# Latent attention: the mask moved from TensorE to VectorE, one head's normalising from VectorE to GpSimd, and a copy moved forward on ScalarE

## The chip, the cores and the metric

The kernel runs on one core of one Trainium2 chip. A core has five engines that run their own instruction streams and wait for one another only at semaphores: TensorE (PE in the profile, PEld for its weight loads), VectorE (DVE), ScalarE (ACT), GpSimd (POOL) and SyncE, which here only issues transfers. The metric is the device time of the whole program in microseconds. All tensors of the changed part are fp32 or fp32r (fp32 rounded for TensorE); the softmax works in fp32.

## The reference, cut to what matters

The program computes two layers of attention and feed-forward on 16 sequences of 128 rows by 256 columns. The change lies in the attention of the second layer, a latent attention with 16 heads. Each sequence attends to a context of 128 keys; a row sees only the keys from 8 before its own segment number up to it:

```
q_nope = (q_c @ W_uq) ; q_rope = rope(q_c @ W_qr)
scores = (q_nope . k_nope + q_rope . k_rope) * scale
good   = (k_ids <= qs) & (k_ids >= qs - LOOKBACK)
scores = where(good, scores, -1e30)
attn   = softmax(scores)
out    = (attn @ v) @ W_o
```

## The kernel before

The second layer's attention is `phase_latent_attention`. Its 16 sequences lie in 4 groups of 4 (`GROUP`), its 16 heads in 8 pairs (`PAIRS`). One step handles one pair of heads for one group, so there are 32 steps; S = 8 it + i numbers them, `it` being the group and `i` the pair. Group 0 and group 3 are written out, groups 1 and 2 run in a hardware loop. Each engine's stream is written by hand in a function of its own (`pe_pass`, `act_pass`, `ve_pass`, `pool_pass`), and the order in these functions is the order of execution.

The parts of a step are spread over several steps of the loop. For pair S they are, in order of data:

- `pe_rot` and `pe_query` (L1672, L1679) project the queries two steps ahead, in pass S-2. VectorE multiplies them by the rotation tables (`ve_rot` L1788, `ve_cos` L1795) and GpSimd adds the two halves (`pool_sum` L1875, two additions a step into `q`).
- `pe_scores` (L1692) writes the scores of both heads into two PSUM banks `sc_ps`, four 128x128 fp32 products for each head, which the profile records as eight. One more product (L1694), the identity by `z.mask`, adds the mask (0 or -1e30) in PSUM.
- `ve_pass` takes the negated row maximum of each head out of PSUM (L1835, `nmax`). `act_exp` (L1761) computes four exponentials a head, from PSUM into `prob` in SBUF, and their row sums. `ve_rec` (L1806) inverts the sums.
- Head 0 is normalised by GpSimd (L1882), head 1 by VectorE (L1810, `ve_norm_odd`), both in `prob`.
- One step later `pe_turn` (L1706) transposes the two heads of `prob` through a single PSUM bank `pT_ps`, one after the other; `act_turn` (L1766) copies each to `pT` in SBUF, and the second transposition waits for the first copy. `pe_values` (L1723) multiplies by the values; its product shares a bank with that of `pe_rot`, so it waits for `rot_done` of VectorE. ScalarE and VectorE split it into a high and a low part (`c_hi` L1770, `c_lo` L1814).
- Two steps later `pe_out` projects it (12 products with 256 columns, of the helper at L929 to L931).

TensorE's order in one pass is: scores of S, turn of head 0 of S-1, `pe_rot` and `pe_query` head 0 of S+2, turn of head 1 of S-1, `pe_query` head 1 of S+2, values of S-1, out of S-2. At the first pair of a group VectorE also copies the group's values (L1820), at the second it adds the finished group to `X` (L1827, two additions), and in the last group it takes statistics for the next stage.

Of the kernel before, what the change touches and what calls it, by code (L numbers as in the profile page):

```python
# [5 lines left out]
F32 = mybir.dt.float32  # L6
# [1613 lines left out]
def phase_latent_attention(nc, e, z, qc_hi, qc_lo, fn):  # L1620
# [4 lines left out]
    with ExitStack() as ctx:  # L1625
# [3 lines left out]
        def sem(name):  # L1629
# [15 lines left out]
        scores_done, max_done, exp_done, rec_done, norm_even, norm_odd = (  # L1645
            sem(n) for n in ("scores_done", "max_done", "exp_done", "rec_done", "norm_even", "norm_odd"))
# [35 lines left out]
        def pe_scores(pe, it, i):  # L1682
            S = it * PAIRS + i
            for h in range(2):
                pe.wait_ge(q_sum, 2 * S + h + 1)
                if not known_before(it, i, 1):
                    pe.wait_ge(exp_done, GROUP * (2 * S - 1 + h))
                for b in range(GROUP):
# [3 lines left out]
                    pe.matmul(sc_ps[h][:, c], q[:, i % 2, h, c], z.key[:, h, at], start=(b == 0), stop=False,  # L1692
                              skip_group_check=True)
                pe.matmul(sc_ps[h][:].rearrange("p (b k) -> p b k", b=GROUP), e.ident_r[:],  # L1694
                          z.mask[:, ds(it * GROUP, GROUP)], start=False, stop=True, skip_group_check=True)\
                    .then_inc(scores_done, 1)
# [60 lines left out]
        def act_exp(act, it, i, h):  # L1757
            S = it * PAIRS + i
            act.wait_ge(max_done, 2 * S + h + 1)
            for b in range(GROUP):  # L1760
                act.activation(prob[:, i % 2, h, b], sc_ps[h][:, b * P:(b + 1) * P], ACT.Exp, bias=nmax[:, i % 2, h, b:b + 1],  # L1761
                               accum_out=sums[:, i % 2, h, b:b + 1]).then_inc(exp_done, 1)
# [9 lines left out]
        def act_pass(act, it, first=False, last=False):  # L1772
            for i in range(PAIRS):
                before = shifted(it, i, -1, first, last)
                act_exp(act, it, i, 0)
                if before:
                    act_turn(act, *before, 0)
# [30 lines left out]
        def ve_norm_odd(ve, it, i):  # L1808
            ve.wait_ge(rec_done, 2 * (it * PAIRS + i) + 2)
            ve.tensor_tensor(prob[:, i % 2, 1], prob[:, i % 2, 1], over_groups(rec[:, i % 2, 1]), ALU.mult).then_inc(norm_odd, 1)  # L1810
# [18 lines left out]
        def ve_pass(ve, it, first=False, last=False):  # L1829
            for i in range(PAIRS):  # L1830
                S = it * PAIRS + i
                before, ahead = shifted(it, i, -1, first, last), shifted(it, i, AHEAD, first, last)
                for h in range(2):
                    ve.wait_ge(scores_done, 2 * S + h + 1)
                    ve.tensor_reduce(nmax[:, i % 2, h], by_batch(sc_ps[h][:]), X_AXIS, ALU.max, negate=True).then_inc(max_done, 1)  # L1835
# [7 lines left out]
                ve_norm_odd(ve, it, i)  # L1843
# [18 lines left out]
        def pool_sum(pool, it, i, h):  # L1862
# [8 lines left out]
            elif not known_before(it, i, 1):  # L1871
                pool.wait_ge(q_sum, 2 * S)
                if not known_before(it, i, AHEAD):
                    pool.wait_ge(norm_even, S - AHEAD + 1)
            pool.tensor_tensor(q[rows, i % 2, h], q[rows, i % 2, h], rot[rows, :], ALU.add).then_inc(q_sum, 1)  # L1875

        def pool_pass(pool, it, first=False, last=False):
            for i in range(PAIRS):
# [3 lines left out]
                pool.tensor_tensor(prob[:, i % 2, 0], prob[:, i % 2, 0], over_groups(rec[:, i % 2, 0]), ALU.mult).then_inc(norm_even, 1)  # L1882
                if ahead:
# [743 lines left out]
```

## Time and profile before

| | us |
|---|---|
| median of 3 runs | 1598.66 (1595.14 to 1599.09) |
| the profiled execution | 1598.51 |
| its span, first to last instruction | 1596.6 |
| TensorE busy over the span | 1481.4 (93%) |
| VectorE, ScalarE, GpSimd busy | 864.9, 666.2, 640.5 |
| latent attention, first scores to the next stage's first product | 1116.77 to 1397.76 |

The span begins with the first instruction and all times in rows are counted from it. Busy time of an engine is the time in which an instruction of it ran; the durations of matmuls are modelled, and neighbours overlap, so that the distance between two starts, not the duration, says what a matmul takes of TensorE's time. What an engine waited for stands in brackets at the end of a row, with the line that released it.

### The profile page before, as it was taken

How to read it: one execution, taken by the hardware profiler on the slowest of the kernel's cores; microseconds unless marked ns; L12 is line 12 of the kernel's file. 1: busy time of each engine (PE TensorE's matmuls, PEld its weight loads, DVE VectorE, ACT ScalarE, POOL GpSimd, SP SyncE). 2: the span in 40 equal slices, each digit the busy share in tenths (PEclk: the TensorE clock that was granted, in tenths of full speed). 3: DMA queues.
4: the chain of work that ended last, by engine and by line, in shares of the span. 5: the costliest groups of instructions: out<-in, count | busy, mean ns of one | idle time of the engine just before them, and what ended most of it. 6: DMA issues, size and time to landing. Idle time of an engine off the chain costs nothing. (4 is left out here: it accounts for less than half of the span.)

```text
span 1596.6 us, 25831 instructions
## 1 busy us (share of the span) xinstructions
PE 1481.4 (93%) x9484; PEld 1316.7 (82%) x9484; DVE 864.9 (54%) x1643; ACT 666.2 (42%) x1912; POOL 640.5 (40%) x498
## 2 busy tenths in 40 slices
PE   3799999999999978999999999968999999869997
PEld 3689999989999867888888888855899999858886
DVE  7744433433346754543334344455666667578885
ACT  3565545444544443322222222234555555444442
POOL 5043421421335521473645545241544444225553
PEclk8899999999999987999999999979999999989998
DMA  6201010010000013223231321141000000000000
GB/s 217 103 1 59 21 54 1 1 54 1 1 1 1 2 36 75 61 81 96 70 104 61 114 60 63 42 136 54 1 1 1 1 0 1 1 1 10 14 14 17
DMA packets 30982, 65.19 MB, mean 41 GB/s; under 512 B 4964, under 2 KB 11428, under 8 KB 29352
## 3 DMA queue, kind: packets, MB, share of 16 engines
q1 hardware_dynamic: 29224, 61.16, 12.2%
q10 hardware_dynamic: 1664, 2.76, 0.6%
q8 instruction: 61, 1.00, 0.3%
q14 instruction: 33, 0.27, 0.1%
HBM read 61.66 MB, written 2.24 MB: 40 GB/s over the span
## 5 line engine op out<-in xcount | busy, mean ns | idle before, releaser
L1214 POOL TENSOR_TENSOR in_lo<-inner,in_hi 128x512 fp32r<-128x512 f32 x100 | 129.4, 1294 | 247.7 <-ACT in_hi L1156 247.7
L1189 DVE TENSOR_TENSOR gated<-m_bank,spread_cw 128x512 f32<-128x512 f32 x100 | 69.1, 691 | 217.6 <-ACT m_bank L1151 217.6
L1151 ACT ACTIVATE m_bank<-m_bank 128x512 f32<-128x512 f32 x100 | 58.1, 582 | 300.6 <-PE m_bank L931 300.4
L712 POOL TENSOR_TENSOR b_prob<-b_prob,b_rec 128x512 f32<-128x512 f32 x64 | 66.7, 1042 | 253.9 <-DVE b_rec L675 253.9
L929 PE MATMUL m_bank<-m_hT_hi,m_hi 128*128 128x512 f32 x400 | 161.4, 404 | 2.3 <-DVE gated L1189 2.3
L930 PE MATMUL m_bank<-m_hT_lo,m_hi 128*128 128x512 f32 x400 | 160.5, 401 | 0.0
L931 PE MATMUL m_bank<-m_hT_hi,m_lo 128*128 128x512 f32 x400 | 160.3, 401 | 0.0
L610 ACT ACTIVATE b_prob<-b_prob,b_nmax 128x128 f32<-128x128 f32 x256 | 99.2, 389 | 79.2 <-DVE b_nmax L669 79.2
L1761 ACT ACTIVATE t_prob<-t_bank,t_nmax 128x128 f32<-128x128 f32 x256 | 90.5, 369 | 90.6 <-DVE t_nmax L1835 90.6
L929 PE MATMUL m_bank<-m_hi,in_hi 128*128 128x256 f32 x400 | 112.4, 281 | 0.0
L929 PE MATMUL b_ring<-hT_hi,w_hi 128*128 128x512 f32 x256 | 107.2, 419 | 4.9 <-DVE ao_lo L642 2.6
L930 PE MATMUL m_bank<-m_lo,in_hi 128*128 128x256 f32 x400 | 111.6, 279 | 0.0
L931 PE MATMUL m_bank<-m_hi,in_lo 128*128 128x256 f32 x400 | 111.4, 279 | 0.0
L1875 POOL TENSOR_TENSOR t_q<-t_q,t_rot 64x512 f32<-64x512 f32 x64 | 88.7, 1386 | 43.6 <-DVE t_q L1795 37.2
L931 PE MATMUL b_ring<-hT_hi,w_lo 128*128 128x512 f32 x256 | 101.9, 398 | 0.0
L930 PE MATMUL b_ring<-hT_lo,w_hi 128*128 128x512 f32 x256 | 101.5, 396 | 0.0
L665 DVE TENSOR_TENSOR b_prob<-b_sc,causal 128x512 f32<-128x512 f32 x64 | 44.1, 691 | 101.5 <-PE b_sc L526 101.2
L931 PEld LDWEIGHTS m_bank<-m_hT_hi,m_lo 128*128 128x128 f32 x400 | 76.6, 192 | 18.8
L929 PEld LDWEIGHTS m_bank<-m_hT_hi,m_hi 128*128 128x128 f32 x400 | 76.7, 192 | 17.1 <-DVE gated L1189 2.7
L1882 POOL TENSOR_TENSOR t_prob<-t_prob,t_rec 128x512 f32<-128x512 f32 x32 | 33.3, 1041 | 138.9 <-DVE t_rec L1806 138.9
L930 PEld LDWEIGHTS m_bank<-m_hT_lo,m_hi 128*128 128x128 f32 x400 | 76.7, 192 | 13.8
L636 DVE COPY v<-b_ring 128x512 f32<-128x512 f32 x64 | 44.0, 691 | 80.3 <-PE b_ring L931 80.1
(320 smaller groups left out, 4414.6 us busy)
## 6 DMA issues: line engine op xcount, KB each, us to landing
spread_cw<-cw_rows SPq DMA_DIRECT2D x104, 128.0 KB, 2.9
w_raw<-in_w_attn SPq DMA_DIRECT2D x8, 1024.0 KB, 5.5
m_raw<-in_w_moe SPq DMA_DIRECT2D x20, 384.0 KB, 3.8
spread_cw<-cw_rows SPq DMA_DIRECT2D x16, 224.0 KB, 2.9
fw_raw<-in_w_ffn SPq DMA_DIRECT2D x1, 3072.0 KB, 10.4
spread_cw<-cw_rows SPq DMA_DIRECT2D x16, 192.0 KB, 2.8
spread_cw<-cw_rows SPq DMA_DIRECT2D x16, 160.0 KB, 2.7
X<-in_x SPq DMA_DIRECT2D x4, 512.0 KB, 12.4
```

Of the source, the lines that this page charges most:

```text
L610: act.activation(prob[:, h, b], prob[:, h, b], ACT.Exp, bias=nmax[:, j % 2, h, b:b + 1], accum_out=sums[:, j % 2, h, b:b + 1]).then_inc(ex ...
L636: ve.tensor_copy(v[:, j % 2, t:t + 2].rearrange("p t c -> p (t c)"), ring[u % RING][:]).then_inc(v_out, 1)
L665: ve.tensor_tensor(prob[:, h], sc_ps[h][:].rearrange("p (b m) -> p b m", b=GROUP), w.causal[:].unsqueeze(1).broadcast_to([P, GROUP, P]), A ...
L712: pool.tensor_tensor(prob[:, h], prob[:, h], over_groups(rec[:, j % 2, h]), ALU.mult).then_inc(norm_done, 1)
L929: pe.matmul(out, l_hi, r_hi, start=start, stop=False, skip_group_check=True)
L930: pe.matmul(out, l_hi, r_lo, start=False, stop=False, skip_group_check=True)
L931: return pe.matmul(out, l_lo, r_hi, start=False, stop=stop, skip_group_check=True)
L1151: act.activation(g_ps[i % 2][:], g_ps[i % 2][:], ACT.Silu).then_inc(silu_done, 1)
L1189: ve.tensor_tensor(gated[:, par], g_ps[par][:], spread_cw[:, j], ALU.mult).then_inc(gated_done, 1)
L1214: pool.tensor_tensor(in_lo[:, i % RING], inner[:, i % 2], in_hi[:, i % RING].bitcast(F32), ALU.subtract).then_inc(in_lod, 1)
L1761: act.activation(prob[:, i % 2, h, b], sc_ps[h][:, b * P:(b + 1) * P], ACT.Exp, bias=nmax[:, i % 2, h, b:b + 1], accum_out=sums[:, i % 2, ...
L1875: pool.tensor_tensor(q[rows, i % 2, h], q[rows, i % 2, h], rot[rows, :], ALU.add).then_inc(q_sum, 1)
```

## The change

The identity product with the mask goes. VectorE adds the mask itself (`ve_mask`): it reads a head's scores from PSUM and `z.mask` from SBUF, writes the sum to `prob` in SBUF, waits for that, and takes the maximum from `prob`. The exponentials then read and write `prob` in place. The next scores of a head wait for that addition (`masked`) and no longer for the exponentials. `ve_norm_odd` goes, and GpSimd normalises head 1 behind head 0 and ahead of its two query additions. On ScalarE the copy of the first turned head of S-1 stands ahead of the exponentials of head 0 of S instead of behind them.

```diff
--- before.py
+++ after.py
@@ -1642,8 +1642,8 @@
         c_ps = b_ps
 
         rot_proj, rot_done, q_proj, cos_done, q_sum = (sem(n) for n in ("rot_proj", "rot_done", "q_proj", "cos_done", "q_sum"))
-        scores_done, max_done, exp_done, rec_done, norm_even, norm_odd = (
-            sem(n) for n in ("scores_done", "max_done", "exp_done", "rec_done", "norm_even", "norm_odd"))
+        scores_done, masked, max_done, exp_done, rec_done, norm_even, norm_odd = (
+            sem(n) for n in ("scores_done", "masked", "max_done", "exp_done", "rec_done", "norm_even", "norm_odd"))
         pT_done, pT_out, pv_done, c_hid, c_lod, wo_done, added, val_in = (
             sem(n) for n in ("pT_done", "pT_out", "pv_done", "c_hid", "c_lod", "wo_done", "added", "val_in"))
 
@@ -1684,16 +1684,14 @@
             for h in range(2):
                 pe.wait_ge(q_sum, 2 * S + h + 1)
                 if not known_before(it, i, 1):
-                    pe.wait_ge(exp_done, GROUP * (2 * S - 1 + h))
+                    pe.wait_ge(masked, 2 * S - 1 + h)
                 for b in range(GROUP):
                     c = slice(b * P, (b + 1) * P)
                     keys = (it * GROUP + b) * P
                     at = slice(keys, keys + P) if isinstance(it, int) else ds(keys, P)
-                    pe.matmul(sc_ps[h][:, c], q[:, i % 2, h, c], z.key[:, h, at], start=(b == 0), stop=False,
-                              skip_group_check=True)
-                pe.matmul(sc_ps[h][:].rearrange("p (b k) -> p b k", b=GROUP), e.ident_r[:],
-                          z.mask[:, ds(it * GROUP, GROUP)], start=False, stop=True, skip_group_check=True)\
-                    .then_inc(scores_done, 1)
+                    mm = pe.matmul(sc_ps[h][:, c], q[:, i % 2, h, c], z.key[:, h, at], start=(b == 0), stop=(b == GROUP - 1),
+                                   skip_group_check=True)
+                mm.then_inc(scores_done, 1)
 
         def pe_turn(pe, it, i, h):
             S = it * PAIRS + i
@@ -1758,7 +1756,7 @@
             S = it * PAIRS + i
             act.wait_ge(max_done, 2 * S + h + 1)
             for b in range(GROUP):
-                act.activation(prob[:, i % 2, h, b], sc_ps[h][:, b * P:(b + 1) * P], ACT.Exp, bias=nmax[:, i % 2, h, b:b + 1],
+                act.activation(prob[:, i % 2, h, b], prob[:, i % 2, h, b], ACT.Exp, bias=nmax[:, i % 2, h, b:b + 1],
                                accum_out=sums[:, i % 2, h, b:b + 1]).then_inc(exp_done, 1)
 
         def act_turn(act, it, i, h):
@@ -1772,9 +1770,10 @@
         def act_pass(act, it, first=False, last=False):
             for i in range(PAIRS):
                 before = shifted(it, i, -1, first, last)
+                if before:
+                    act_turn(act, *before, 0)
                 act_exp(act, it, i, 0)
                 if before:
-                    act_turn(act, *before, 0)
                     act_turn(act, *before, 1)
                 act_exp(act, it, i, 1)
                 if before:
@@ -1805,9 +1804,17 @@
             ve.wait_ge(exp_done, GROUP * (2 * S + h + 1))
             ve.reciprocal(rec[:, i % 2, h], sums[:, i % 2, h]).then_inc(rec_done, 1)
 
-        def ve_norm_odd(ve, it, i):
-            ve.wait_ge(rec_done, 2 * (it * PAIRS + i) + 2)
-            ve.tensor_tensor(prob[:, i % 2, 1], prob[:, i % 2, 1], over_groups(rec[:, i % 2, 1]), ALU.mult).then_inc(norm_odd, 1)
+        def ve_mask(ve, it, i, h):
+
+
+            S = it * PAIRS + i
+            ve.wait_ge(scores_done, 2 * S + h + 1)
+            if not known_before(it, i, 2):
+                ve.wait_ge(pT_done, 2 * (S - 2) + h + 1)
+            ve.tensor_tensor(prob[:, i % 2, h], by_batch(sc_ps[h][:]), z.mask[:, ds(it * GROUP, GROUP)].bitcast(F32),
+                             ALU.add).then_inc(masked, 1)
+            ve.wait_ge(masked, 2 * S + h + 1)
+            ve.tensor_reduce(nmax[:, i % 2, h], prob[:, i % 2, h], X_AXIS, ALU.max, negate=True).then_inc(max_done, 1)
 
         def ve_values(ve, it, i):
             ve.wait_ge(c_hid, it * PAIRS + i + 1)
@@ -1831,8 +1838,7 @@
                 S = it * PAIRS + i
                 before, ahead = shifted(it, i, -1, first, last), shifted(it, i, AHEAD, first, last)
                 for h in range(2):
-                    ve.wait_ge(scores_done, 2 * S + h + 1)
-                    ve.tensor_reduce(nmax[:, i % 2, h], by_batch(sc_ps[h][:]), X_AXIS, ALU.max, negate=True).then_inc(max_done, 1)
+                    ve_mask(ve, it, i, h)
                 if ahead:
                     ve_rot(ve, *ahead)
                     ve_cos(ve, *ahead, 0)
@@ -1840,7 +1846,6 @@
                 if ahead:
                     ve_cos(ve, *ahead, 1)
                 ve_rec(ve, it, i, 1)
-                ve_norm_odd(ve, it, i)
                 if before:
                     ve_values(ve, *before)
                 if i == 0:
@@ -1871,7 +1876,7 @@
             elif not known_before(it, i, 1):
                 pool.wait_ge(q_sum, 2 * S)
                 if not known_before(it, i, AHEAD):
-                    pool.wait_ge(norm_even, S - AHEAD + 1)
+                    pool.wait_ge(norm_odd, S - AHEAD + 1)
             pool.tensor_tensor(q[rows, i % 2, h], q[rows, i % 2, h], rot[rows, :], ALU.add).then_inc(q_sum, 1)
 
         def pool_pass(pool, it, first=False, last=False):
@@ -1880,6 +1885,8 @@
                 ahead = shifted(it, i, AHEAD, first, last)
                 pool.wait_ge(rec_done, 2 * S + 1)
                 pool.tensor_tensor(prob[:, i % 2, 0], prob[:, i % 2, 0], over_groups(rec[:, i % 2, 0]), ALU.mult).then_inc(norm_even, 1)
+                pool.wait_ge(rec_done, 2 * S + 2)
+                pool.tensor_tensor(prob[:, i % 2, 1], prob[:, i % 2, 1], over_groups(rec[:, i % 2, 1]), ALU.mult).then_inc(norm_odd, 1)
                 if ahead:
                     pool_sum(pool, *ahead, 0)
                     pool_sum(pool, *ahead, 1)
```

On VectorE, one step in the first group before, from the maxima of S to the low part of S-1 (`t_bank` is PSUM, `t_nmax` the maximum, `t_q` the query, `t_rec` the inverted sum, `l_mask` the mask):

```order
L1835 TENSOR_REDUCE t_nmax<-t_bank 128x4 x2
L1788 TENSOR_TENSOR t_rot<-t_bank,l_tab 128x512
L1795 TENSOR_TENSOR t_q<-t_bank,l_tab 128x512
L1806 RECIPROCAL t_rec<-t_sums 128x4
L1795 TENSOR_TENSOR t_q<-t_bank,l_tab 128x512
L1806 RECIPROCAL t_rec<-t_sums 128x4
L1810 TENSOR_TENSOR t_prob<-t_prob,t_rec 128x512
L1814 TENSOR_TENSOR t_c_lo<-t_bank,t_c_hi 128x512
```

and the same step in the changed kernel:

```order
L1814 TENSOR_TENSOR t_prob<-t_bank,l_mask 128x512
L1817 TENSOR_REDUCE t_nmax<-t_prob 128x4
L1814 TENSOR_TENSOR t_prob<-t_bank,l_mask 128x512
L1817 TENSOR_REDUCE t_nmax<-t_prob 128x4
L1787 TENSOR_TENSOR t_rot<-t_bank,l_tab 128x512
L1794 TENSOR_TENSOR t_q<-t_bank,l_tab 128x512
L1805 RECIPROCAL t_rec<-t_sums 128x4
L1794 TENSOR_TENSOR t_q<-t_bank,l_tab 128x512
L1805 RECIPROCAL t_rec<-t_sums 128x4
L1821 TENSOR_TENSOR t_c_lo<-t_bank,t_c_hi 128x512
```

Two additions now stand ahead of the rotation product `t_rot`, and one multiplication less ahead of the low part `t_c_lo`.

On ScalarE, the same step before (`t_pT` is a turned head, `t_c_hi` the high part):

```order
L1761 ACTIVATE t_prob,t_sums<-t_bank,t_nmax 128x128 x4
L1766 ACTIVATE t_pT<-t_bank 128x512 x2
L1761 ACTIVATE t_prob,t_sums<-t_bank,t_nmax 128x128 x4
L1770 ACTIVATE t_c_hi<-t_bank 128x512
```

and in the changed kernel:

```order
L1764 ACTIVATE t_pT<-t_bank 128x512
L1759 ACTIVATE t_prob,t_sums<-t_prob,t_nmax 128x128 x4
L1764 ACTIVATE t_pT<-t_bank 128x512
L1759 ACTIVATE t_prob,t_sums<-t_prob,t_nmax 128x128 x4
L1768 ACTIVATE t_c_hi<-t_bank 128x512
```

The first copy now stands ahead of the first four exponentials, and the exponentials read SBUF in place of PSUM.

## Rows read from the trace of the kernel before

**Rows 1.** Windows: stretch, busy PE, PEld, DVE, ACT, POOL, granted clock, DMA, GB/s

```profile
1240.00:1300.00 60.00, 59.86 (x441) 54.45 (x440) 39.29 (x67) 32.13 (x133) 26.74 (x21) 1.00 0.00 0
1129.20:1132.50 3.30, 3.30 (x18) 3.30 (x17) 2.31 (x3) 1.45 (x9) 2.42 (x2) 0.54 0.00 0
```

**Rows 2.** Timeline of TensorE, one step: start, us, engine, line, out<-in, records

```profile
1244.26 1.05 PE L1692 MATMUL t_bank<-l_key,t_q 128*128 x8
1245.07 0.47 PE L1694 MATMUL t_bank<-l_mask,ident_r 128*128 x1
1245.38 1.05 PE L1692 MATMUL t_bank<-l_key,t_q 128*128 x8
1246.19 0.48 PE L1694 MATMUL t_bank<-l_mask,ident_r 128*128 x1
1246.51 0.60 PE L1706 MATMUL t_bank<-ident,t_prob 128*128 128x128 f32 x4
...
1248.44 0.63 PE L1706 MATMUL t_bank<-ident,t_prob 128*128 128x128 f32 x4
...
1249.62 1.95 PE L1723 MATMUL t_bank<-t_pT,t_val 128*128 128x128 f32 x16
...
1252.84 1.05 PE L1692 MATMUL t_bank<-l_key,t_q 128*128 x8
```

**Rows 3.** Timeline of VectorE and ScalarE in the same step

```profile
1245.58 0.69 DVE L1835 TENSOR_REDUCE t_nmax<-t_bank 128x4 f32<-128x512 f32 x1 [1.11 <-PE t_bank L1694]
...
1247.94 0.69 DVE L1788 TENSOR_TENSOR t_rot<-t_bank,l_tab 128x512 f32<-128x512 f32 x1 [0.54 <-PE t_bank L931]
...
1249.11 0.60 ACT L1766 ACTIVATE t_pT<-t_bank 128x512 f32<-128x512 f32 x1 [0.81 <-PE t_bank L1706]
...
1251.60 0.60 ACT L1770 ACTIVATE t_c_hi<-t_bank 128x512 fp32r<-128x512 f32 x1 [0.49 <-PE t_bank L1723]
```

**Rows 4.** Lines, 1130 to 1380 us: busy us, mean ns, idle before

```profile
L1875 POOL TENSOR_TENSOR t_q<-t_q,t_rot 64x512 f32<-64x512 f32 x58 | 80.7, 1392 | 9.4 <-DVE t_q L1795 3.7 <-POOL t_q L1875 2.9 <-POOL t_prob L1882 0.5
...
L1810 DVE TENSOR_TENSOR t_prob<-t_prob,t_rec 128x512 f32<-128x512 f32 x29 | 31.3, 1080 | 1.0
L1882 POOL TENSOR_TENSOR t_prob<-t_prob,t_rec 128x512 f32<-128x512 f32 x29 | 30.2, 1041 | 128.8 <-DVE t_rec L1806 128.8
```

**Rows 5.** Source lines of the first attention: ns min/median/max

```profile
L665 DVE TENSOR_TENSOR b_prob<-b_sc,causal x64: 671/692/693, 78.1 to 576.1; 128x512 f32<-128x512 f32 x64
...
L610 ACT ACTIVATE b_prob<-b_prob,b_nmax x256: 384/387/403, 80.3 to 580.1; 128x128 f32<-128x128 f32 x128
```

**Rows 6.** Timeline there, VectorE's causal adds and maximum beside a GpSimd product

```profile
521.76 1.92 POOL L2006 TENSOR_TENSOR fw_raw<-w_raw,fw_scale 128x1024 f32<-128x1024 f32 x1
...
522.35 0.69 DVE L665 TENSOR_TENSOR b_prob<-b_sc,causal 128x512 f32<-128x512 f32 x1 [3.11 <-PE b_sc L526]
...
523.25 0.69 DVE L665 TENSOR_TENSOR b_prob<-b_sc,causal 128x512 f32<-128x512 f32 x1 [0.20 <-PE b_sc L526]
...
523.85 0.68 DVE L669 TENSOR_REDUCE b_nmax<-b_prob 128x4 f32<-128x512 f32 x1
```

**Rows 7.** The tile of the group's values: ns min/median/max

```profile
L1820 DVE COPY t_val<-l_val x4: 1026/1039/1634, 1123.6 to 1330.3; 128x768 f32<-128x768 f32 x2, 128x768 f32 x2
```

**Rows 8.** Timeline of TensorE and VectorE in the second step

```profile
1126.43 0.69 DVE L1788 TENSOR_TENSOR t_rot<-t_bank,l_tab 128x512 f32<-128x512 f32 x1
...
1127.99 0.63 PE L1706 MATMUL t_bank<-ident,t_prob 128*128 128x128 f32 x4 [2.66 <-ACT t_pT L1766]
...
1129.16 3.35 PE L1723 MATMUL t_bank<-t_pT,t_val 128*128 128x128 f32 x16
...
1132.30 1.32 PE L1692 MATMUL t_bank<-l_key,t_q 128*128 128x128 f32 x8
```

**Rows 9.** Timeline of TensorE in the last two steps

```profile
1377.42 0.63 PE L1706 MATMUL t_bank<-ident,t_prob 128*128 128x128 f32 x4 [1.41 <-ACT t_pT L1766]
...
1385.42 0.63 PE L1706 MATMUL t_bank<-ident,t_prob 128*128 128x128 f32 x4 [1.41 <-ACT t_pT L1766]
```

## The prediction

> **What bounds the kernel now.** The windows come first: between 1240 and 1300 us TensorE is busy for 59.86 of 60 us at the full granted clock (1.00, that is 2.4 GHz), VectorE for 39.29, ScalarE for 32.13 and GpSimd for 26.74 [rows 1]. So in the steady steps of the latent attention the bound is TensorE's own stream, and what leaves that stream shortens the step as long as no other engine becomes late. Next is TensorE's timeline: a step lasts 8.58 us, from the scores at 1244.26 to the next at 1252.84 [rows 2]. Counted from its start, the first mask product begins at 0.81 and what follows it at 1.12, the second at 1.93 and what follows it at 2.25: they take 0.31 and 0.32 us of the stream. The turn of head 1 begins at 4.18 and the values at 5.36 [rows 2]. Then the other engines' rows in that step say where they hand over to TensorE [rows 3]. Last come the steps that are not like the others: the second step with a wait of 2.66 us [rows 8], and the last two with waits of 1.41 us [rows 9], all for ScalarE's copy of a turned head, which stands behind four exponentials.
>
> **The sum for a steady step.** Without the two mask products TensorE's stream is 0.63 us shorter: the turn of head 0 begins at 1.62, that of head 1 at 3.55, the values at 4.73, the next step at 7.95. This holds if the four engines deliver in time, so I walk through them with durations from rows.
>
> VectorE. Its maximum now starts at 1.32, which is 0.04 after the modelled end of the mask product (0.81 + 0.47) [rows 2, 3]. The addition of the mask will start as long after the last score product, which ends at 1.05: 1.09. No row of the latent attention shows such an addition. The first attention has the same form, PSUM and SBUF to SBUF over 512 columns: 692 ns in the median and 693 at most [rows 5], and 0.69 beside a GpSimd product too [rows 6]. The other bound is a VectorE product of two SBUF operands, which takes 1.08 us in the mean while GpSimd works [rows 4]. I take 0.69, as the form is the same. The maximum must wait for the addition; the product that now waits for the instruction ahead of it on its own engine has idled 1.0 us in 29 times, 0.03 each [rows 4]. From SBUF a maximum takes 0.68, and two VectorE instructions that don't wait start 0.60 apart (523.25 and 523.85) [rows 6]. So: addition 1.09, maximum 1.81, addition 2.41, maximum 3.13, rotation product 3.73, which lasts 0.69 [rows 3] to 4.42. The values wait for it. With 0.1 for the handover (an estimate, above the 0.04 that TensorE to ScalarE takes in rows 2 and 3, 1248.44 + 0.63 to 1249.11) TensorE may go on at 4.52; it arrives at 4.73. The cover is 0.2 us, the thinnest place of the change. Behind it, VectorE loses the product of 1.08 and ends its step earlier than its addition of the next step is due: the low part, below, ends at 8.04, the next addition is due at 7.95 + 1.09 = 9.04, so 1.0 us is spare.
>
> ScalarE. The turn of head 0 ends at 1.62 + 0.60, its copy runs from 2.26 to 2.86 (0.60 and the handover of 0.04, rows 3). The maximum of head 0 is there at 2.50, so the exponentials now wait for the copy and not for it, 0.4 us. They read SBUF; the first attention's do so too, at 387 ns each, 1.55 for four [rows 5]: 2.86 to 4.41. Copy of head 1 from 4.41 to 5.01; TensorE needs it for the second half of the values, at 4.73 plus half of 1.95 [rows 2], about 5.7. Exponentials of head 1 to 6.56. The high part starts 1.98 after the values' start (1249.62 to 1251.60, rows 2 and 3), at 6.71, so it doesn't wait for the exponentials; it ends at 7.31 and the low part at 8.04.
>
> GpSimd. A second normalising product of 1.04 [rows 4] starts after the second inverted sums, at about 6.9, and ends at 7.95; the two query additions behind it take 1.39 each [rows 4] with their gaps, to about 11.0, 3.1 us into the next step. Their first reader is the rotation product of that step at 3.73, which would overwrite their input. That leaves 0.6 us. Turning head 1 needs the normalised head only at 3.55 of the next step.
>
> So a steady step is 7.95 us, 0.63 less. The copy that is moved forward hides nothing new there: TensorE gets to the turn of head 1 without waiting today.
>
> **Steps that differ.** The program's 32 steps then give:
> - First step: two mask slots, no wait behind them, 0.6 us less.
> - Second step: the copy no longer stands behind the exponentials, so the wait of 2.66 us goes [rows 8]. What is late next is the rotation product, which today ends at 1127.12, 2.0 ahead of the values at 1129.16 [rows 8]. Four more additions (2.9 us) and one product less (1.08) stand ahead of it by then; it comes up to 1.8 later, and less by what of this falls into VectorE's idle time. The values start between 0.1 and 1.9 earlier; I take 1.0.
> - The clock: behind that wait TensorE ran at a granted clock of 0.54 from 1129.20 to 1132.50, near its lower level of 1.2 GHz [rows 1], and the values took 3.35 there [rows 8] and not 1.95 [rows 2]. With shorter idle pieces this may or may not go: 0 to 1.4, I take 0.7 less.
> - Steps 3 to 30: 28 times 0.63, 17.6 us less.
> - At the three group borders among these VectorE's end of step grows. The copy of the group's values takes 1.03 to 1.63 us [rows 7]; from 8.04 that ends at 9.07 to 9.67, where 9.04 is due, and with the cover of 0.2 TensorE loses 0 to 0.4. One step later two additions into X, 0.69 each as VectorE's other products of this width and ready about 0.3 after the step's end, end at about 9.6: 0 to 0.3. Together up to 2.2 in three borders. I take 1.7 more, as GpSimd is busy at that very time.
> - Last two steps: today 8.00 each (1377.42 to 1385.42), with 1.41 of waiting [rows 9]. With the copy ahead of the exponentials the turn of head 1 moves to about 3.0, but the second half of the values now waits for the second copy, 5.01 + 0.1. Today it starts at about 5.6. So 0.5 less each, 1.0 in all.
>
> Sum: 0.6 + 1.0 + 0.7 + 17.6 - 1.7 + 1.0 = 19.2 us less. The profiled execution took 1598.5 us, 1.9 more than its span and 0.2 under the median, so the forecast is 1598.5 - 19.2 = **1579.3 us**. The stages behind begin as they do now, that much earlier.
>
> On the value copy, the rows show one of four at 1.63 and the fastest at 1.03 [rows 7]. The Trainium skill (SBUF — State Buffer, section "SBUF: two separate sides") has a rule for such a spread: VectorE and GpSimd share a port pair as an exclusive lock, so that whichever instruction comes second waits for the other to end. By it the copy would be the slow one whenever a query addition begins first, which is what I took; were it always the fast one, the time would come out at about 1578. No row here shows the copy beside the additions in their new place.
>
> **Rivals.**
> - The rotation product becomes the bound. If the mask additions meet GpSimd's query additions, which will run in the first 3 us of the step, and take the 1.08 of the SBUF product, the chain grows by 0.78, the values wait to 5.30 and a step takes 8.52: 28 times 0.06 is left, 1.7 for 17.6, and the time, with the 1.6 of the other terms, is 1595. Against it stands the addition of 0.69 beside a GpSimd product [rows 6]. Half of it (0.4 on the chain, 0.2 a step) gives 1584.
> - The slots don't come free in full. In front of a mask product or behind it TensorE may now hide weight loads that would show without it. If half of 0.63 stays, the time is 1588. The eight products of a head run 0.10 apart with their own loads [rows 2], which speaks against it.
> - Slower than before. The same place, but the additions cost more: the step gets longer than 8.58 when the rotation product ends after 5.26, that is when each addition takes over 1.11 us. At 1.38, twice the 0.69, the chain is 1.38 longer, the values start at 5.90, the step is 9.12, and the time 1598.5 + 28 x 0.54 - 1.6 = 1612. The additions do stand on the way from the scores to everything else, and nothing of this kernel's latent attention shows one.
> - The change not doing what it says: the mask product is gone from TensorE's stream, that is sure; that the time is nonetheless within the noise needs the first rival in full.
>
> **How the numbers follow.** The forecast holds with 0.75; the first rival in part with 0.08 and in full with 0.05; the second with 0.07; the slower one with 0.05. The forecast's terms alone reach from 22.5 less (wait, clock and borders at their best) to 16.5 less, 1576 to 1582. For errors of 0.1 to 0.3 us in the cover of 0.2, which count 28 times, and for the second rival I take 1574 to 1591. A measurement here can tell about 0.3% (4.8 us) from no change. Faster than that: 0.75, 0.08, 0.07 and a little of the rest, 0.90; within it 0.05; slower 0.05.
>
> **What would show it.** In the changed profile steady steps are 7.95 us from score to score; TensorE waits for nothing at the values in most steps and for some tenths of `t_rot` in the first two steps of a group; the mask additions take 0.69; the waits of TensorE for `t_pT` are gone or under 1 us; ScalarE's exponentials of head 0 start right behind a copy. Additions over 0.8 us, or a wait for `t_rot` in every step, would prove the step walk wrong; steps of over 8.1 us without waits would prove the slot wrong.

## The result and the profile after

The changed kernel takes 1579.04 us in the median of 6 runs (1574.79 to 1585.66), the kernel before 1598.88 (6 runs, 1595.14 to 1602.76): a ratio of 0.988 with a 95% interval of 0.985 to 0.991. The forecast was 1579.3. The profiled execution took 1580.39 us with a span of 1578.6, at nearly the same mean granted clock as before, 0.967.

The whole gain lies in the latent attention. From its first score product to the first product of the next stage it lasts 1379.44 - 1117.82 = 261.62 us, and 1397.76 - 1116.77 = 280.99 before: 19.37 less. What lies ahead of it took 1.05 us longer in this profile, and what lies behind it 0.3 us longer.

Start with the windows again (stretch, busy PE, PEld, DVE, ACT, POOL, granted clock, DMA share, GB/s). The first row is the 60 us that [rows 1] show of before, the second the values of the second step.

```profile
1240.00:1300.00 60.00, 59.99 (x459) 55.99 (x458) 42.58 (x78) 36.15 (x145) 34.61 (x31) 1.00 0.00 0
1129.30:1131.50 2.20, 2.15 (x19) 2.18 (x20) 1.29 (x4) 0.49 (x4) 1.49 (x2) 1.00 0.00 0
```

TensorE stays the bound (59.99 of 60 us), VectorE now works 42.58 us for 39.29, ScalarE 36.15 for 32.13 and GpSimd 34.61 for 26.74. Next TensorE's timeline in that step, which answers to [rows 2]:

```profile
1235.57 1.95 PE L1692 MATMUL t_bank<-l_key,t_q 128*128 x16
1237.36 0.60 PE L1704 MATMUL t_bank<-ident,t_prob 128*128 128x128 f32 x4
...
1238.27 0.39 PE L931 MATMUL t_bank<-qc_hi,l_wb_lo 96*128 x1
1238.49 0.39 PE L929 MATMUL t_bank<-qc_hi,l_wa_hi 96*128 x1
...
1239.18 0.60 PE L1704 MATMUL t_bank<-ident,t_prob 128*128 128x128 f32 x4
...
1240.32 1.95 PE L1721 MATMUL t_bank<-t_pT,t_val 128*128 128x128 f32 x16
...
1243.54 0.72 PE L1692 MATMUL t_bank<-l_key,t_q 128*128 x5
```

A step is 1243.54 - 1235.57 = 7.97 us, where it was 8.58. The score products, sixteen records now, run through, and the turn of head 0 begins 1.79 after their start, for 2.25 before (1246.51 - 1244.26 in [rows 2]). The values begin at 4.75, for 5.36. The other engines in the same step, for [rows 3]:

```profile
1236.67 0.69 DVE L1814 TENSOR_TENSOR t_prob<-t_bank,l_mask 128x512 f32<-128x512 f32 x1 [1.00 <-PE t_bank L1692]
...
1237.39 0.69 DVE L1817 TENSOR_REDUCE t_nmax<-t_prob 128x4 f32<-128x512 f32 x1
...
1238.00 0.60 ACT L1764 ACTIVATE t_pT<-t_bank 128x512 f32<-128x512 f32 x1 [3.06 <-PE t_bank L1704]
1238.00 0.68 DVE L1814 TENSOR_TENSOR t_prob<-t_bank,l_mask 128x512 f32<-128x512 f32 x1
...
1239.32 0.68 DVE L1787 TENSOR_TENSOR t_rot<-t_bank,l_tab 128x512 f32<-128x512 f32 x1
...
1240.03 0.58 ACT L1764 ACTIVATE t_pT<-t_bank 128x512 f32<-128x512 f32 x1
...
1242.31 0.60 ACT L1768 ACTIVATE t_c_hi<-t_bank 128x512 fp32r<-128x512 f32 x1 [0.16 <-PE t_bank L1721]
```

Counted from 1235.57, VectorE's addition starts at 1.10, the maximum at 1.82, the second addition at 2.43, the rotation product at 3.75; it ends at 4.43, 0.32 ahead of the values. ScalarE's first copy runs at 2.43 and no longer waits behind exponentials; the second at 4.46, the high part at 6.74. The groups of the stretch (busy us, mean ns, idle before), for [rows 4]:

```profile
L1880 POOL TENSOR_TENSOR t_q<-t_q,t_rot 64x512 f32<-64x512 f32 x58 | 74.2, 1280 | 9.0 <-POOL t_prob L1889 4.2 <-POOL t_q L1880 2.2
...
L1814 DVE TENSOR_TENSOR t_prob<-t_bank,l_mask 128x512 f32<-128x512 f32 x58 | 39.7, 685 | 19.2 <-PE t_bank L1692 19.1
```

The mask addition takes 685 ns in the mean of 58, the query additions on GpSimd 1280.

The steps that are not like the others stand in these three fences. First the second step (all engines; a number in brackets is the idle time before, and who ended it), for [rows 8]:

```profile
1123.90 0.78 DVE L1827 COPY t_val<-l_val 128x768 f32<-128x768 f32 x1
1124.22 1.35 POOL L1889 TENSOR_TENSOR t_prob<-t_prob,t_rec 128x512 f32<-128x512 f32 x1
...
1128.56 0.69 DVE L1787 TENSOR_TENSOR t_rot<-t_bank,l_tab 128x512 f32<-128x512 f32 x1 [1.24 <-POOL t_q L1880]
...
1129.35 0.91 PE L1721 MATMUL t_bank<-t_pT,t_val 128*128 128x128 f32 x6 [1.86 <-issue]
```

Then the borders between groups, VectorE and GpSimd, for [rows 7] (`t_val<-l_val` is the copy of the group's values; the first three rows are from the first border, the last from the third):

```profile
1187.17 2.82 POOL L1880 TENSOR_TENSOR t_q<-t_q,t_rot 64x512 f32<-64x512 f32 x2
...
1187.24 1.61 DVE L1827 COPY t_val<-l_val 128x768 f32 x1
1188.78 0.68 DVE L1814 TENSOR_TENSOR t_prob<-t_bank,l_mask 128x512 f32<-128x512 f32 x1
...
1315.85 0.55 DVE L1827 COPY t_val<-l_val 128x768 f32<-128x768 f32 x1
```

And TensorE in the last step but one, for [rows 9]:

```profile
1358.97 0.63 PE L1704 MATMUL t_bank<-ident,t_prob 128*128 128x128 f32 x4 [0.78 <-ACT t_pT L1764]
...
1360.89 1.16 PE L1721 MATMUL t_bank<-t_pT,t_val 128*128 128x128 f32 x8 [0.40 <-ACT t_pT L1764]
```

The wait of 1.41 for the copy is now 0.78, and the values are cut in two by a wait of 0.40 for the second copy; the last step repeats this. A step is 7.51 us, and was 8.00.

### The profile page after: what moved, and what is told of

It reads as the page before. It is cut to its first block and busy times, and to the rows that moved or that the text cites. A ratio compares the mean times of both kernels' runs of the same rounds, so it can differ in the third digit from the quotient of the medians.

```text
span 1578.6 us, 25829 instructions
## 1 busy us (share of the span) xinstructions
PE 1464.9 (93%) x9420; PEld 1306.3 (83%) x9420; DVE 867.8 (55%) x1675; ACT 670.9 (43%) x1912; POOL 667.0 (42%) x530
## 5 line engine op out<-in xcount | busy, mean ns | idle before, releaser
L1759 ACT ACTIVATE t_prob<-t_prob,t_nmax 128x128 f32<-128x128 f32 x256 | 99.0, 392 | 7.7 <-DVE t_nmax L1817 7.7
L1880 POOL TENSOR_TENSOR t_q<-t_q,t_rot 64x512 f32<-64x512 f32 x64 | 81.9, 1279 | 43.6 <-DVE t_q L1794 33.9
L626 ACT ACTIVATE ao_hi<-b_ring 128x512 fp32r<-128x512 f32 x64 | 38.2, 597 | 102.9 <-PE b_ring L573 102.9
```

What stands on the lines that cost most here:

```text
L1759: act.activation(prob[:, i % 2, h, b], prob[:, i % 2, h, b], ACT.Exp, bias=nmax[:, i % 2, h, b:b + 1], accum_out=sums[:, i % 2, h, b:b + 1 ...
```

## The experiments

All are read in the same way: the median against the kernel before on the same chip, and the lengths of the 32 steps, from score products to score products. The stage is as above. The kernel before ran at 1598.45 and 1598.69 us in these jobs.

**One part undone: the copies behind the exponentials again.**

```diff
-                if before:
-                    act_turn(act, *before, 0)
                 act_exp(act, it, i, 0)
                 if before:
+                    act_turn(act, *before, 0)
                     act_turn(act, *before, 1)
```

> The changed kernel with ScalarE's order put back: the copy of the first turned head stands behind the four exponentials of head 0 again; the mask stays on VectorE and both normalising products on GpSimd. Theory A (TensorE's mask slots are the gain, the moved copy is the condition for it): the maximum of head 0 is ready at 2.50 of a step, the exponentials run 2.54 to 4.09, the copy to 4.69, the turn of head 1 starts at 4.8 and not at 3.55, so every step grows by 1.25 to 9.2 us; with the first and last steps about 1616 us, slower than both kernels, and TensorE waits for t_pT at the turn in nearly every step. Theory B (the moved copy is worth something only in the steps that waited before: second, last two): 1582 us, steady steps stay at 7.97.

Measured: 1621.22 us, ratio 1.015 (1.012 to 1.018), slower than before. A steady step is 9.20 us, the stage 304.8. ScalarE and TensorE in such a step:

```profile
1226.31 0.40 ACT L1759 ACTIVATE t_prob<-t_prob,t_nmax 128x128 f32<-128x128 f32 x1 [3.17 <-DVE t_nmax L1816]
...
1228.58 0.63 PE L1704 MATMUL t_bank<-ident,t_prob 128*128 128x128 f32 x4 [1.05 <-ACT t_pT L1764]
```

and the total of that wait from 1130 us on (us, times, longest):

```profile
PE t_bank L1704 <- ACT t_pT L1764: 34.7, 29, 2.5
```

The exponentials now wait for an addition and a maximum (3.17 us idle at 1226.31), and the copy behind them keeps TensorE from the turn of head 1 in the 29 steps from there on. With the mask on VectorE, the order on ScalarE isn't a refinement but the condition: without it the rest of the change costs 23 us. The expectation of about 1616 had the step right; the borders (9.37 to 9.63) and the last step but one (10.13) were longer.

**The same part alone: the kernel before, with only the copies moved ahead.**

```diff
+                if before:
+                    act_turn(act, *before, 0)
                 act_exp(act, it, i, 0)
                 if before:
-                    act_turn(act, *before, 0)
                     act_turn(act, *before, 1)
```

> The kernel before with the new ScalarE order alone; the mask stays on TensorE and head 1 on VectorE. Theory A: steady steps stay at 8.58; the waits of TensorE for the copy in the second step and the half clock behind it go, and those at the borders: 2 to 4 us less than before, 1595 to 1597. Theory B (the order is the gain): 1580 us, steps of about 8.0.

Measured: 1592.44 us (10 runs), ratio 0.997 (0.995 to 0.998). Steps of 8.44 from the third to the thirtieth, borders too; 8.39 the second, 7.85 the last but one; stage 273.38. So the copy order alone takes 7.6 of the 19.4 us from the stage, 2.8 of them in the second step, which ran at a granted clock of 1.00 here as in the changed kernel's first profile. The expectation of 8.58 for a steady step was wrong. The TensorE timeline, one step with the mask products still in it:

```profile
1233.78 0.60 PE L1706 MATMUL t_bank<-ident,t_prob 128*128 128x128 f32 x4
...
1235.61 0.60 PE L1706 MATMUL t_bank<-ident,t_prob 128*128 128x128 f32 x4
...
1236.75 1.95 PE L1723 MATMUL t_bank<-t_pT,t_val 128*128 128x128 f32 x16
...
1239.97 1.06 PE L1692 MATMUL t_bank<-l_key,t_q 128*128 x8
...
1242.22 0.60 PE L1706 MATMUL t_bank<-ident,t_prob 128*128 128x128 f32 x4
```

The scores, masks included, take 2.25 as before (1239.97 to 1242.22). But the turn of head 1 follows that of head 0 after 1.83, and after 1.93 in [rows 2] (1246.51 to 1248.44), and the values follow it after 1.14, for 1.18. That is 0.14 a step. The kernel before shows it in one place only, as idle time of the weight load (PEld) in front of that turn, put down to "issue". The copy that it waits for ends at 1247.69 + 0.61 = 1248.30, 0.11 ahead of the load:

```profile
1247.69 0.61 ACT L1766 ACTIVATE t_pT<-t_bank 128x512 f32<-128x512 f32 x1
...
1248.41 0.42 PEld L1706 LDWEIGHTS t_bank<-ident,t_prob 128*128 128x128 f32 x4 [0.35 <-issue]
```

The same load here has none:

```profile
1235.38 0.59 PEld L1706 LDWEIGHTS t_bank<-ident,t_prob 128*128 128x128 f32 x4
```

So TensorE did lose time to ScalarE's late copy in every steady step of before, although no row of its products shows a wait there.

**The mask left out, as a bound for what the additions cost.** The exponentials read the scores from PSUM again, and the next scores wait for them, as before.

```diff
-            ve.tensor_tensor(prob[:, i % 2, h], by_batch(sc_ps[h][:]), z.mask[...].bitcast(F32), ALU.add)...
-            ve.tensor_reduce(nmax[:, i % 2, h], prob[:, i % 2, h], X_AXIS, ALU.max, negate=True)...
+            ve.tensor_reduce(nmax[:, i % 2, h], by_batch(sc_ps[h][:]), X_AXIS, ALU.max, negate=True)...
```

> The changed kernel with the mask left out altogether: the maximum and the exponentials read the unmasked scores from PSUM, no addition on VectorE and no mask product on TensorE. Theory A: steady steps stay at 7.97, since the additions lie beside TensorE's work; only the borders (1.3 us over their steps) get better: 1576 to 1578. Theory D (VectorE's additions hold up each step somewhat): steps of 7.8 or less, 1573 or less.

Measured: 1581.51 us, ratio 0.990 (0.986 to 0.993), stage 261.59. A steady step is 7.97 again:

```profile
1191.54 1.95 PE L1692 MATMUL t_bank<-l_key,t_q 128*128 x16
1193.33 0.60 PE L1704 MATMUL t_bank<-ident,t_prob 128*128 128x128 f32 x4
...
1196.29 1.95 PE L1721 MATMUL t_bank<-t_pT,t_val 128*128 128x128 f32 x16
...
1199.51 1.73 PE L1692 MATMUL t_bank<-l_key,t_q 128*128 x14
```

Counted from 1191.54, these are the starts of the changed kernel: 1.79, 4.75, 7.97. The additions cost nothing in a steady step. At the borders they do: here those steps are 7.97 too, where the changed kernel has 8.05, 8.24, 8.24. That the time isn't below the changed kernel's, as the expectation of 1576 to 1578 had it, comes from the second and third steps, 10.52 and 8.60 for 9.53 and 8.14; a stretch in them ran at a granted clock of 0.50, which is 1.2 GHz, the lower of TensorE's two levels:

```profile
1134.00:1136.00 2.00, 2.00 (x12) 2.00 (x10) 0.00 (x0) 0.60 (x1) 1.83 (x2) 0.50 0.00 0
```

**The addition done twice, to find where it decides.**

```diff
+            ve.tensor_tensor(prob[:, i % 2, h], by_batch(sc_ps[h][:]), z.mask[...].bitcast(F32), ALU.add).then_inc(masked_once, 1)
+            ve.wait_ge(masked_once, 2 * S + h + 1)
             ve.tensor_tensor(prob[:, i % 2, h], by_batch(sc_ps[h][:]), z.mask[...].bitcast(F32), ALU.add).then_inc(masked, 1)
```

> The changed kernel with each mask addition done twice, the second behind the first (same result in the same place). It measures the cover of VectorE's chain. Theory A (the additions are free only up to the cover of 0.2 to 0.3 us in front of the values): the rotation product ends 1.44 later, at 5.86 of a step, the values wait to 5.96 instead of 4.75, steady steps are 9.1 to 9.2, TensorE waits for t_rot in every step, about 1615 us, slower than before the change. Theory E (VectorE, busy for 55% of the span, hides them anyway): 1579 to 1583 us.

Measured: 1618.82 us, ratio 1.012 (1.010 to 1.014); steps of 9.24, stage 301.06. The scores, the chain on VectorE, and the values (the view ends within the scores):

```profile
1225.84 1.39 PE L1693 MATMUL t_bank<-l_key,t_q 128*128 x11
...
1226.94 0.69 DVE L1815 TENSOR_TENSOR t_prob<-t_bank,l_mask 128x512 f32<-128x512 f32 x1 [1.00 <-PE t_bank L1693]
...
1227.66 0.69 DVE L1818 TENSOR_TENSOR t_prob<-t_bank,l_mask 128x512 f32<-128x512 f32 x1
...
1231.03 0.68 DVE L1788 TENSOR_TENSOR t_rot<-t_bank,l_tab 128x512 f32<-128x512 f32 x1
...
1231.77 2.05 PE L1722 MATMUL t_bank<-t_pT,t_val 128*128 128x128 f32 x16 [1.01 <-DVE t_rot L1788]
```

Two more additions put 2 x 0.72 = 1.44 on the chain (1226.94 to 1227.66 is one). The values begin at 1231.77 - 1225.84 = 5.93 of the step, for 4.75: 1.18 later, so 0.26 of the 1.44 was hidden. That is the cover, which the prediction worked out as 0.2. The step grew by 9.24 - 7.97 = 1.27, as the way from the values to the next scores is 0.09 longer behind this wait.

**The norm of head 1 back on VectorE.** VectorE normalises head 1 behind `ve_rec` as before, and GpSimd's second product goes, so that its query additions wait for `norm_even`; the rest is the changed kernel.

```diff
-                pool.wait_ge(rec_done, 2 * S + 2)
-                pool.tensor_tensor(prob[:, i % 2, 1], prob[:, i % 2, 1], over_groups(rec[:, i % 2, 1]), ALU.mult).then_inc(norm_odd, 1)
...
                 ve_rec(ve, it, i, 1)
+                ve.wait_ge(rec_done, 2 * S + 2)
+                ve.tensor_tensor(prob[:, i % 2, 1], prob[:, i % 2, 1], over_groups(rec[:, i % 2, 1]), ALU.mult).then_inc(norm_odd, 1)
```

> The changed kernel with head 1 normalised by VectorE again. Theory A: VectorE has about 1.0 us spare at the end of a step, so a product of 1.08 beside GpSimd fits into steady steps (7.97 to 8.0) and costs only at the group borders and takes away a wait in the second step: 1579 to 1582 us. Theory C (relieving VectorE is a good part of the gain): its product pushes the low part and the next mask addition, steps of 8.3 and more, 1589 us or above.

Measured: 1584.45 us, ratio 0.992 (0.989 to 0.995), stage 269.38, 7.8 more than in the changed kernel's first profile and 5.8 more than in its second (263.53, below). The steady step stays at 7.97; the second step is 11.73, the longest steps at the borders are 8.49 to 8.85, and most of the last group's steps, with their statistics, 8.4 to 8.8. The second step ran at half the granted clock (third number from the end), as in the changed kernel's second profile and not its first:

```profile
1126.00:1128.50 2.50, 2.50 (x14) 2.50 (x13) 1.91 (x4) 1.15 (x6) 2.20 (x2) 0.50 0.00 0
```

VectorE, GpSimd and TensorE at a border:

```profile
1191.98 2.96 POOL L1882 TENSOR_TENSOR t_q<-t_q,t_rot 64x512 f32<-64x512 f32 x2 [0.17 <-POOL t_prob L1889]
1192.05 1.77 DVE L1850 TENSOR_TENSOR t_prob<-t_prob,t_rec 128x512 f32<-128x512 f32 x1
...
1198.91 1.27 PE L1721 MATMUL t_bank<-t_pT,t_val 128*128 128x128 f32 x9 [0.60 <-DVE t_rot L1787]
```

The expectation of 1579 to 1582 was too low: the product, 1.08 us in the mean in [rows 4], takes 1.77 beside GpSimd's additions at the borders here, and the last group's extra work on VectorE was left out of it.

**The rotation product ahead of head 1's addition.** It can, as its operand is the query and not the scores.

```diff
-                for h in range(2):
-                    ve_mask(ve, it, i, h)
+                ve_mask(ve, it, i, 0)
                 if ahead:
                     ve_rot(ve, *ahead)
+                ve_mask(ve, it, i, 1)
+                if ahead:
                     ve_cos(ve, *ahead, 0)
```

> The changed kernel with VectorE's rotation product of S+2 between the two heads' masking instead of behind both. Theory A: its end moves from 4.4 to about 3.7 of a step, the cover in front of the values grows to about 0.9, and the longer steps at the group borders (8.05, 8.24, 8.24) go back to 7.97: 1.4 us off the attention, 260 us from its first scores to the next stage's first product instead of 261.6; steady steps stay 7.97; the second step stays as it is, since there the rotation product waits for GpSimd. Rival F (the borders are late for another reason, the copy of the turned head behind late exponentials): borders unchanged, and the later maximum of head 1 costs some tenths in each step.

Measured: 1583.42 us, ratio 0.989 (0.988 to 0.991), stage 264.14. The steps at the borders are 7.97 to 8.01 now, but the second step is 11.30, at a granted clock of 1.00 throughout, the third is 9.44, and the first group's other steps are 8.01 to 8.02. VectorE in the second and the third step:

```profile
1132.44 0.69 DVE L1787 TENSOR_TENSOR t_rot<-t_bank,l_tab 128x512 f32<-128x512 f32 x1 [2.55 <-POOL t_q L1881]
...
1140.46 0.69 DVE L1787 TENSOR_TENSOR t_rot<-t_bank,l_tab 128x512 f32<-128x512 f32 x1 [1.81 <-POOL t_q L1881]
```

The rotation product that is 1.3 earlier in the queue waits for GpSimd's additions to the query, whose input it would overwrite: 2.55 and 1.81 us. The borders alone don't show that the larger cover did it: the copy of the values took 0.62 there (1193.29), and 1.61 in the changed kernel (1187.24).

**The same, and GpSimd adds the query before it normalises head 1.** The two `pool_sum` calls go between the two products (the edit moves them and makes them wait for `norm_even`).

```diff
+                if ahead:
+                    pool_sum(pool, *ahead, 0)
+                    pool_sum(pool, *ahead, 1)
                 pool.wait_ge(rec_done, 2 * S + 2)
                 pool.tensor_tensor(prob[:, i % 2, 1], ..., ALU.mult).then_inc(norm_odd, 1)
-                if ahead:
-                    pool_sum(pool, *ahead, 0)
-                    pool_sum(pool, *ahead, 1)
```

> As e6, and GpSimd does its two query additions between the two normalising products instead of behind both. Theory A: in the second step the rotation product no longer waits for the additions held behind the second normalising product; that step gets 1.0 us shorter than 9.5 and the half clock behind it stays away; borders at 7.97, steady steps 7.97: 259 us for the attention. Rival G (the second normalising product, now about 2 us later, holds up the turn of head 1): steps of 8.1 and more, with TensorE waiting for the normalised head 1.

Measured: 1582.01 us, ratio 0.990 (0.988 to 0.991), stage 263.45. All steps from the third to the thirtieth are 7.97, borders too. The second is 12.86, since there the turn of head 1 now waits for its norm:

```profile
1124.39 1.03 POOL L1893 TENSOR_TENSOR t_prob<-t_prob,t_rec 128x512 f32<-128x512 f32 x1
...
1125.48 0.97 PE L1704 MATMUL t_bank<-ident,t_prob 128*128 128x128 f32 x4 [2.09 <-POOL t_prob L1893]
```

The second step ran at half the granted clock again (0.50 from 1126.0 to 1128.5), so it is set beside the changed kernel's second profile, which did too (below): of the 1.6 us that the steps from the third to the thirtieth gave against it, the second step took 1.5 (12.86 for 11.37).

**The changed kernel again, on the chip of the last two.**

> The changed kernel once more, beside the others and on their chip: about 1579 us. Open is the second step's clock: if the half clock behind the second step's wait comes and goes from run to run, that step is 9.5 with the next 8.1 (full clock, as in its first profile) or 10.5 with 8.6 (half clock, as in the run without a mask).

Measured: 1580.15 us, ratio 0.988 (0.986 to 0.991). Its stage is 263.53, 1.9 more than in the first profile of the same kernel, and nearly all of that is the second step: 11.37, where the expectation had 9.5 or 10.5 and the first profile 9.53. The rotation product and TensorE's values there:

```profile
1126.57 0.69 DVE L1787 TENSOR_TENSOR t_rot<-t_bank,l_tab 128x512 f32<-128x512 f32 x1 [1.25 <-POOL t_q L1880]
...
1127.36 3.46 PE L1721 MATMUL t_bank<-t_pT,t_val 128*128 128x128 f32 x16 [1.86 <-issue]
```

and the window inside the values (the granted clock is the third number from the end):

```profile
1128.00:1130.00 2.00, 2.00 (x12) 2.00 (x11) 0.60 (x2) 0.00 (x0) 1.98 (x2) 0.50 0.00 0
```

These two waits are the same as in the first profile to 0.01 us (1.25 and 1.86); the granted clock is 0.50 and was 1.00. From the values to the next scores it is 1130.62 - 1127.36 = 3.26, where it was 1131.21 - 1129.35 = 1.86, so the clock makes 1.40. The other 0.44 lies ahead of the wait: the turn of head 0 waits 1.13 for its norm (at 1122.33) and waited 0.68 (at 1124.31).

The full clock of the first profile is the exception among the kernels without the mask product: the one above, the one without a mask and those with the copies behind, the addition twice, the norm on VectorE or the sums first show a stretch at 0.50 in the second step (in part the third), and only the rotation product between shows 1.00.

The medians of the two orders tried on VectorE and GpSimd lie within the runs of the changed kernel, and no version that was run beats it. Set beside profiles of the same clock, the stage with the rotation product between is 2.5 longer (264.14 for 261.62) and the one with the sums first equal (263.45 for 263.53).

## Why the prediction was right, step by step

**The steady step: right in size, made of two other parts.** It predicted 0.63 less, and 0.61 came. But "they take 0.31 and 0.32 us of the stream" read a slot as the distance from a mask product's start to what follows it. The eight products of a head take 0.895 us when another product follows (1.79 / 2 in the profile after), and a mask product followed them after 0.81. So the slot was worth 0.23 each, 2.25 - 1.79 = 0.46 in all, which is the rest of the step between the moved copy and the changed kernel (8.44 - 7.97 = 0.47). 0.23 is also the distance of the products of 512 columns in the profile after (1238.27 to 1238.49). The Trainium skill, page "TensorE: Matmul & The Clock Gate", section "Back-to-back issue gap", puts an isolated product of 512 columns about 216 ns from the next, and one in a sustained stream about 131 ns. These rows are from a full stream, and they agree with the first figure and not with the second; by the first, an estimate for the two slots is 0.43. The prediction's walk started the turn of head 0 at 1.62; it starts at 1.79. Why the mask product could follow 0.09 earlier than a score product does, the trace doesn't show.

The other 0.14 came from the sentence "TensorE gets to the turn of head 1 without waiting today", which is wrong: the copy alone gives 8.58 to 8.44. The two errors, -0.16 and +0.14, cancel, and that is luck: over the 28 steps they are 4.5 us too much and 3.9 too little. The second rival, slots that don't come free in full, was a quarter true, for another reason than the one named.

**The walk of the four engines: right, but for the slots.** Predicted and measured, in us from the step's start: addition 1.09 and 1.10, maximum 1.81 and 1.82, second addition 2.41 and 2.43, rotation product 3.73 and 3.75, values 4.73 and 4.75, high part 6.71 and 6.74. The price of the addition, taken from another attention with the same operands at 0.69, was 0.685. The walk stood on the moved copy, though: with the copy behind the exponentials the same additions made the step 9.20. The slower rival had its place right and its price wrong: at 1.38 an addition it gave a step of 9.12, and with two additions in place of one, 0.72 + 0.69 = 1.41, it was 9.24 with TensorE waiting for the rotation product. On TensorE and ScalarE what follows the slots is late by their error: the turn of head 0 at 1.79 for 1.62, the first copy at 2.43 for 2.26. GpSimd's query additions, taken at 1.39, took 1.28, and in a steady step nothing waits for them.

**Borders: direction right, 0.7 too dear.** Seven steps at the borders are longer than 7.97, by 0.08, 0.27, 0.27, 0.06, 0.27, 0.27 and 0.13, 1.4 in all; before had 0.4 there already (three steps longer than 8.58 by 0.5, two shorter by 0.1), so the change costs 1.0 for the 1.7 taken. The value copy took 1.61 and 1.63 beside the query additions at the first two borders, where it began 0.07 and 0.05 behind one, but 0.55 at the third, where it began 0.11 ahead of one (1315.85). The step that begins with the copy and the one that begins with the additions into X lose 0.27 each, as said. That the step ahead of them loses 0.08 was not foreseen, and the last border, with 0.13 in all, was cheaper than taken: behind the copy of 0.55 the step is 7.97.

**The second step: size near, mechanism wrong.** Predicted 1.0 from the wait and 0.7 from the clock, measured 1.66 in the first profile. But the values begin only 0.38 earlier in the step (7.67 for 8.05), and 1.28 comes from the clock behind them (1.86 to the next scores for 3.14): the wait was taken too high, the clock too low, and that they add up is luck again. The copy's wait went, as said. What was late next is the rotation product, as said too, but not because "four more additions" stand ahead of it: VectorE was idle for 1.24 us in front of it, waiting for GpSimd's query additions (1128.56), which the second normalising product had pushed back. And the gain isn't steady: with the clock at half the same step took 11.37, more than the 11.19 of before. The term of 0.7 for the clock was the middle of 0 and 1.4, and the two profiles show about the two ends (1.86 and 3.26 from the values to the next scores, for 3.14 before).

**First and last steps: right.** 4.34 to 3.86, 0.48 for 0.6 (the slot again); 0.50 and 0.47 for 0.5 each.

**The sum.** Measured in the first profile: 0.48 + 1.66 + 16.26 (steps 3 to 30, borders included) + 0.97 = 19.37; predicted 0.6 + 1.7 + 15.9 + 1.0 = 19.2. In the second profile the stage is 280.99 - 263.53 = 17.5 shorter. The forecast of 1579.3 lies 0.3 from the median, while single runs spread from 1574.8 to 1585.7; so close a hit is chance, a gain of 17 to 20 us is not. One sum of the prediction's range is off: its terms at their worst (0.1 for the wait, nothing for the clock, 2.2 for the borders) give 17.1 less, not 16.5.

**What the two halves are worth.** From the stage lengths: the copies alone -7.6; mask and norms alone +23.8 (304.8 - 281.0); both -19.4 in the first profile and -17.5 in the second. They don't add up, since the moved copy removes the wait that the additions make. The prediction named the copy's move as a gain only where a wait stood in the trace; it didn't price the change without it. GpSimd's part (head 1's norm) gives nothing in a steady step and 5.8 us in the others, by profiles with the same clock in the second step; the 7.8 against the first profile holds the clock's share too.

## What to carry to other kernels

What an instruction takes of a full TensorE stream is the change of the whole chain when it goes, so compare the spacing of equal products without it, not its start to the next start. A TensorE that is busy for 59.86 of 60 us may still lose 0.14 us to a wait in every step of 8.58: look at the idle time of its weight loads, also where it is put down to "issue". When an operation is moved from a full engine onto a chain, work out the cover of that chain, and what stands behind it on the other engines; here the place of one copy separates 20 us less from 23 us more.

## What the runs showed of the hardware

- An addition of a PSUM and an SBUF operand on VectorE kept its price beside a busy GpSimd: 0.68 at 1188.78, while GpSimd's additions ran. A copy or a product from SBUF operands alone didn't. The copy of the values took 0.55 where it began ahead of GpSimd's addition (1315.85), which then took 1.57 for 1.27; it took 1.61 where it began 0.07 behind one (1187.24). VectorE's product for head 1 took 0.69 in the last two steps of the kernel before, where GpSimd did nothing, and 1.77 at a border with the norm on VectorE (1192.05), 0.07 behind an addition of 1.29. The Trainium skill (SBUF — State Buffer, section "SBUF: two separate sides") has the second engine wait for the whole of the other's instruction. The rows agree in both orders, to 0.14: behind the copy a full wait of 0.44 and then 1.27 would be 1.71 for the addition, and it took 1.57; a full wait for the first addition (1187.17 + 1.27 = 1188.44) and then 0.55 would be 1.75 for the copy, and it took 1.61; for the product it would be 1.22 + 0.69 = 1.91, and it took 1.77. GpSimd's recorded spans are rough, so the 0.14 stays open.
- The same kernel ran its second step at a granted clock of 1.00 in one profile and 0.50 in another, which made 1.40 us of the 1.84 between them. In both TensorE had waited 1.86 just before. Gains of that size in a step behind waits can't be read from one profile.
